# Rotary attention: neighbouring rows exchanged by DMA from a ScalarE copy, and the last maximum by a reduction along an axis

### What is the reference?

```python
def rotate_half(x):
    x1 = x[..., ::2]; x2 = x[..., 1::2]
    return jnp.stack((-x2, x1), axis=-1).reshape(x.shape)
def apply_rope(t):
    ...
    return t * cos + rotate_half(t) * sin
...
q, k, v = (split_heads(q), split_heads(k), split_heads(v))   # 16 heads of 64
q = apply_rope(q)
k = apply_rope(k)
k = jnp.concatenate([pm, k], axis=2); v = jnp.concatenate([pm, v], axis=2)
scores = jnp.einsum('bhid,bhjd->bhij', q, k) * scale
scores = jnp.where(causal, scores, jnp.finfo(scores.dtype).min)
attn = jax.nn.softmax(scores, axis=-1)
out = jnp.einsum('bhij,bhjd->bhid', attn, v)
return out.transpose(0, 2, 1, 3).reshape(b, n, heads * dim_head) @ w_out.T
```

### What does the change do?

VectorE's `stream_shuffle` goes. ScalarE copies the projection from PSUM into `raw` (`keep_raw`), and SyncE issues two transfers for each projection, each of 64 rows of 2 KB, that write the odd rows of `raw` into the even rows of `swapped` and the other way round (`swap_rows`). GpSimd multiplies what has landed and adds it to VectorE's product. The product now goes straight into `rot`, which gets two buffers, as does `swapped`; `raw` has one. TensorE's next projection waits for `raw_kept`, ScalarE's copy, which itself waits for VectorE's multiplication of the same projection. In a slot ScalarE makes the copy of the queries' projection ahead of the first exponential, that of the keys' behind it. The maximum of the last query tile over 512 columns goes into column 5 of `mx`, beside column 4, and a reduction over the two columns replaces the `tensor_tensor`.

```diff
@@ -775,17 +775,18 @@
...
-        ab=sb("ab",[P,2,T]) if rope else None
-        rot=sb("rot",[P,1 if rope else 2,T])
+        swapped=sb("swapped",[P,2,T]) if rope else None; raw=sb("raw",[P,T]) if rope else None
+        rot=sb("rot",[P,2,T])
         PH=sb("PH",[P,2,PCOLS],F16); PL=sb("PL",[P,2,PCOLS],F16); P32=sb("P32",[P,2,2,PM+T])
         ao=sb("ao",[P,NP_,2,T],F16) if rope else sb("ao",[P,NP_,T]); o32=sb("o32",[P,QT,2,DH]); inv=sb("inv",[P,2,QT])
-        mx=sb("mx",[P,2,5]); mparts=sb("mparts",[P,QT,P],BF16)
+        mx=sb("mx",[P,2,6]); mparts=sb("mparts",[P,QT,P],BF16)
...
+        raw_kept,swapped_in=[sem(n) for n in "raw_kept,swapped_in".split(",")]
         tail_in=[sem(f"tail_in{i}") for i in range(4)] if rope else None
...
@@ -795,7 +796,7 @@
         block=ctx.enter_context(nc.Block())
         def batch(it,n): return (it*BPI+n//NP_)%NB
         def h_of(n): return hT[:,(n//NP_)%HB]
-        def rot_of(j): return rot[:,0 if rope else j%2]
+        def rot_of(j): return rot[:,j%2]
         def head(h): return slice(h*DH,(h+1)*DH)
         def by_head(x): return x.rearrange("p (h d) -> p h d",h=2)
         @block.tensor
@@ -803,7 +804,7 @@
             pe.wait_ge(cleared,6)
             def project(it,j):
                 n,what=divmod(j,2); m=n%NP_
-                pe.wait_ge(evac,it*2*S+j)
+                pe.wait_ge(raw_kept if rope else evac,it*2*S+j)
                 if what==0:
                     pe.wait_ge(added[0],batches_out(it,n-2))
                     if m==0:
@@ -891,7 +892,7 @@
             def outputs(it,n,m,pairs):
                 if pairs[0]==0:
                     pe.wait_ge(o_low if rope else o_kept,it*S+n+1)
-                    if m==0: pe.wait_ge(evac,it*2*S+2*(n+3)+2)
+                    if m==0: pe.wait_ge(raw_kept if rope else evac,it*2*S+2*(n+3)+2)
                 for q in pairs:
                     if rope:
                         for i,(wpart,opart) in enumerate(((0,0),(1,0),(0,1))):
@@ -954,28 +955,25 @@
             dve.wait_ge(cleared,6)
             def rotate(it,j):
                 n,what=divmod(j,2)
-                if rope:
-                    if j: dve.wait_ge(summed,it*2*S+j)
-                    dve.wait_ge(proj,it*2*S+j+1)
-                    nc.vector.tensor_tensor(ab[:,0],pj[:,:],c_.tab[:,0],ALU.mult)
-                    nc.vector.stream_shuffle(ab[:,1],pj[:,:],[i^1 for i in range(32)]).then_inc(evac,1)
+                if j>1: dve.wait_ge(lo,it*2*S+j-1)
+                dve.wait_ge(proj,it*2*S+j+1)
+                if rope: nc.vector.tensor_tensor(rot_of(j),pj[:,:],c_.tab[:,0],ALU.mult).then_inc(evac,1)
                 else:
-                    if j>1: dve.wait_ge(lo,it*2*S+j-1)
-                    dve.wait_ge(proj,it*2*S+j+1)
                     nc.vector.tensor_scalar(rot_of(j),pj[:,:],c_.bias(batch(it,n),what,n%NP_),c_.gate(batch(it,n),n%NP_),ALU.add,ALU.mult).then_inc(evac,1)
             def maxima(it,n,g):
                 dve.wait_ge(s_done,it*S*NG+n*NG+g+1)
                 at=0
                 for qt in GROUPS[g]:
                     w_=min(key_columns(qt),T)
-                    i=nc.vector.tensor_reduce(out=mx[:,:,qt:qt+1],in_=s_ps[:,:,at:at+w_],axis=X_AX,op=ALU.max); at+=w_
+                    top=5 if rope and qt==QT-1 else qt
+                    i=nc.vector.tensor_reduce(out=mx[:,:,top:top+1],in_=s_ps[:,:,at:at+w_],axis=X_AX,op=ALU.max); at+=w_
                 if rope and GROUPS[g]==(QT-2,): i=nc.vector.tensor_reduce(out=mx[:,:,4:5],in_=s_ps[:,:,at:at+PM],axis=X_AX,op=ALU.max)
                 i.then_inc(maxed,1)
             def split_max(it,n):
                 base=(it*S+n)*(2 if rope else 1)
                 dve.wait_ge(maxed,it*S*NG+n*NG+NG)
                 if rope:
-                    nc.vector.tensor_tensor(mx[:,:,3:4],mx[:,:,3:4],mx[:,:,4:5],ALU.max).then_inc(m_step,1)
+                    nc.vector.tensor_reduce(out=mx[:,:,QT-1:QT],in_=mx[:,:,4:6],axis=X_AX,op=ALU.max).then_inc(m_step,1)
                     dve.wait_ge(m_step,base+1)
                 if n: dve.wait_ge(m_turned,it*S+n)
                 hi_,lo_=[mparts[:,:,:].rearrange("p q (h d) -> p h q d",h=2)[:,:,:,part] for part in range(2)]
@@ -1043,11 +1041,17 @@
                 def tail_rows(b,n):
                     rows=c_.tails[bass.ds(b,1),:,n%NP_].rearrange("a m part h d -> (a m) part h d")
                     sp.dma_start(V[0:PM,n%4,QT,:,:,0:DH],rows).then_inc(tail_in[n%4],16)
+                def swap_rows(it,j):
+                    sp.wait_ge(raw_kept,it*2*S+j+1)
+                    for r in range(2): sp.dma_start(swapped[r::2,j%2],raw[1-r::2,:]).then_inc(swapped_in,16)
+                def rope_slot(it,s):
+                    if s>=1:
+                        sp.wait_ge(pv_done,it*S*QT+s*QT)
+                        tail_rows(batch(it,s+3),s+3)
+                    swap_rows(it,2*(s+2))
+                    swap_rows(it,2*(s+2)+1)
                 for n in range(4): tail_rows(0,n)
-                with loop(nc,sp,NB//BPI) as it:
-                    for n in range(4,S+4):
-                        sp.wait_ge(pv_done,it*S*QT+(n-3)*QT)
-                        tail_rows(batch(it,n),n)
+                slots(rope_slot,sp)
                 for i in range(4): sp.wait_ge(tail_in[i],16*(NB*NP_//4+1))
         else: c_.select(nc,block,ctx,hi)
         @block.scalar
@@ -1062,6 +1066,11 @@
             def keep_max(it,n):
                 act.wait_ge(m_turned,it*S+n+1)
                 nc.scalar.activation(mT[:,:],mtp[:,0:T],ACT.Copy).then_inc(m_copied,1)
+            def keep_raw(it,j):
+                act.wait_ge(evac,it*2*S+j+1)
+                if j: act.wait_ge(swapped_in,32*(it*2*S+j))
+                if j>1: act.wait_ge(summed,it*2*S+j-1)
+                nc.scalar.activation(raw[:,:],pj[:,:],ACT.Copy).then_inc(raw_kept,1)
             def exps(it,n,t):
                 act.wait_ge(st_done,it*S*QT+n*QT+t+1)
                 if n: act.wait_ge(pv_done,it*S*QT+(n-1)*QT+t+1)
@@ -1093,7 +1102,9 @@
                 if s>=0: keep_max(it,s)
                 if new_batch(s): high_tokens(it,s+3)
                 if s>=-1: high_values(it,s+1)
+                keep_raw(it,2*(s+2))
                 if s>=0: exps(it,s,0)
+                keep_raw(it,2*(s+2)+1)
                 if s>=1: keep_outputs(it,s-1)
                 if s>=0: exps(it,s,1)
                 high(it,2*(s+2))
@@ -1115,12 +1126,11 @@
         @block.gpsimd
         def _(pool):
             def turn(it,j):
-                pool.wait_ge(evac,it*2*S+j+1)
-                nc.gpsimd.tensor_tensor(ab[:,1],ab[:,1],c_.tab[:,1],ALU.mult).then_inc(turned,1)
+                pool.wait_ge(swapped_in,32*(it*2*S+j+1))
+                nc.gpsimd.tensor_tensor(swapped[:,j%2],swapped[:,j%2],c_.tab[:,1],ALU.mult).then_inc(turned,1)
             def sum_up(it,j):
-                if j: pool.wait_ge(lo,it*2*S+j)
                 pool.wait_ge(turned,it*2*S+j+1)
-                nc.gpsimd.tensor_tensor(rot_of(j),ab[:,0],ab[:,1],ALU.add).then_inc(summed,1)
+                nc.gpsimd.tensor_tensor(rot_of(j),rot_of(j),swapped[:,j%2],ALU.add).then_inc(summed,1)
             def low(it,j):
                 n,what=divmod(j,2)
                 pool.wait_ge(hi,it*2*S+j+1)
```

### What does the profiler show before the change?

How to read it: one execution, slowest core, us unless ns; L and a number is a source line. 1 busy time by engine, 2 the same in 40 slices (tenths; PEclk the granted TensorE clock), 3 DMA queues, 4 the chain that set the end, 5 groups by cost and what they waited for, 6 DMA issues and landing times. The chain is left out here.

```text
span 3885.8 us, 143648 instructions
## 1 busy us (share of the span) xinstructions
PE 3168.8 (82%) x58952; PEld 2406.2 (62%) x58952; DVE 2272.2 (58%) x6737; ACT 1688.4 (43%) x5145; POOL 1213.8 (31%) x1528
## 2 busy tenths in 40 slices
PE   8577668888988888559986799999999979999571
PEld 5445368888888888535532466666666667777451
DVE  4457744444444444368866788898888845555223
ACT  2149433333333333247743455555555534444230
POOL 0022410000000000023320555655555644444332
PEclk9789855555555555589998899999999955555786
DMA  4011010000000000011101000000000011010336
GB/s 130 0 43 51 6 44 25 14 25 14 19 20 14 25 14 25 5 34 24 24 1 51 2 2 3 3 2 3 2 3 2 3 57 35 30 35 26 104 101 172
DMA packets 112968, 115.96 MB, mean 30 GB/s; under 512 B 55041, under 2 KB 96458, under 8 KB 112371
## 3 DMA queue, kind: packets, MB, share of 16 engines
q1 hardware_dynamic: 104674, 87.36, 7.9%
q0 software_dynamic: 7824, 21.46, 1.5%
HBM read 79.65 MB, written 29.13 MB: 28 GB/s over the span
## 5 line engine op out<-in xcount | busy, mean ns | idle before, releaser
L660 PE MATMUL banks<-hp,whp 128*128 128x8 f16 x24576 | 741.4, 168 | 117.7 <-DVE hp L727 117.7
L660 PEld LDWEIGHTS banks<-hp,whp 128*128 128x128 f16 x24576 | 697.7, 104 | 178.6 <-DVE hp L727 169.6
L693 ACT ACTIVATE ig<-banks 128x32 f32<-128x32 f32 x512 | 101.2, 198 | 577.2 <-PE banks L660 577.2
L722 DVE SCALAR_TENSOR_TENSOR carry<-ig 128x16 f32<-128x16 f32 x512 | 92.5, 181 | 424.9 <-ACT ig L693 424.9
L630 POOL COPY HT<-hist 128x128 f32 x64 | 21.3, 408 | 986.3 <-DVE hp L732 986.3
L1720 PE MATMUL rnn_banks<-rnn_hp,rnn_whp 128*128 128x8 f16 x6144 | 286.3, 171 | 37.6 <-ACT rnn_hp L1778 15.9
L1069 ACT ACTIVATE att_PH<-att_stp 128x1024 f16<-128x1024 f32 (+3 forms) x258 | 183.4, 711 | 301.3 <-PE att_stp L871 301.3
L1720 PEld LDWEIGHTS rnn_banks<-rnn_hp,rnn_whp 128*128 128x128 f16 x6144 | 248.9, 107 | 104.7 <-ACT rnn_hp L1778 74.9
L638 PE MATMUL banks<-xs,wxp 128*128 128x64 f16 x3168 | 263.8, 241 | 0.0
L1128 POOL TENSOR_TENSOR att_QK<-att_rot,att_QK 128x512 f16<-128x512 f32 x133 | 185.4, 1394 | 243.4 <-ACT att_QK L1061 243.4
L988 DVE TENSOR_TENSOR att_PL<-att_P,att_PH 128x1024 f16<-128x1024 f32 (+3 forms) x257 | 236.0, 957 | 0.5 <-issue 0.2
(11 more groups left out here) (583 smaller groups left out, 7767.7 us busy)
## 6 DMA issues: line engine op xcount, KB each, us to landing
gen_w<-in_L_cond_W_dram SPq DMA_DIRECT2D x32, 512.0 KB
exp_xt<-expert_rows_scratch SPq DMA_DIRECT2D x80, 129.0 KB
edge_cb<-cols_scratch SPq DMA_DIRECT2D x16, 512.0 KB, 3.6
XT<-expert_found_scratch SPq DMA_DIRECT2D x16, 512.0 KB, 4.9
mod_xn<-in_x_dram SPq DMA_DIRECT2D x8, 512.0 KB
XT<-in_xT_dram SPq DMA_DIRECT2D x1, 4096.0 KB
out_dram<-exp_ob SPq DMA_DIRECT2D x64, 64.0 KB, 2.2
attw_st<-in_L_attn_w_qkvT_dram SPq DMA_DIRECT2D x6, 512.0 KB
```

The source lines that it names most:

```text
L660: last=nc.tensor.matmul(out, whp[:,wpart,k,col:col+128], hp[:,k,hpart], start=False,stop=True,skip_group_check=True)
```

### How long did it take before?

| | |
|---|---|
| time before, median of 3 runs | 3890.47 us (3887.66 to 3893.08) |
| the profiled execution, its own time | 3887.78 us |
| span of the profile | 3885.8 us |
| rotary attention, first to last use of the rotation | 2150.4 to 3103.7 us |
| in 2400 to 2640 us: TensorE busy | 222.32 us of 240 |
| VectorE busy | 203.60 us |
| ScalarE busy | 134.70 us |
| GpSimd busy | 138.31 us |
| granted TensorE clock there | 1.00 of full speed |
| VectorE L960, multiplication by cosines, mean | 682 ns |
| ScalarE L1061, rounding of the sum, mean | 622 ns |
| ScalarE L1069, the 1024-wide exponential, in two following slots | starts at 2420.68 and 2434.67 us |

### Did it help?

The edit cost 2.3% of the run time.

| | before | after |
|---|---|---|
| time, median of 8 runs | 3891.34 us | 3978.55 us (3974.43 to 3988.30) |
| span of the profile | 3885.8 us | 3972.9 us |

The ratio is 1.023, with a 95% interval of 1.0219 to 1.0242: the kernel became 87 us slower.

A forecast was written before the change was run, and what follows sets the result against it. VectorE paced the 14.0 us attention slots; after losing 1.9 us there, a 13.5 us round through the exchange would limit them. Saving 0.5 to 0.7 us over 64 slots, 32 to 45 us, gave 3853 us, between 3822 and 3892.

The forecast's parts named there:

- The transfers take about 2.5 us before GpSimd can go on.: Exchange in the attention stage: a 64 KB transfer lands in 2.2 us; for two of 128 KB, 2.5 us was estimated.
- The rival case on the slow side: Attention exchange: transfers of 4 us or more, round 15 us, about 1 us lost per slot, about 3950 us; slower had 0.17.
- A slot takes 14.0 us now, the new round 13.5 us, so 0.5 to 0.7 us are saved.: Attention's 64 slots: the longer path through the exchange limits each slot, leaving 32 to 45 us saved over the stage.
- back to the multiplication of the keys: End of the round: transposed scores lead back to the keys' projection after 2.8 us; hand-overs in the round add 0.4 us.
- the round would become the limit: Attention slots: the 13.5 us path between multiplications of the keys' projection, not VectorE's 12.1 us, would limit a slot.
- GpSimd's work stays.: Attention slots: GpSimd's work was taken as unchanged, with product 1.27, low parts 1.49 and 1.16, sum 1.87 us.
- VectorE's at 12.1 us: Attention slot: VectorE's time after the change, with 1.9 us per slot removed by dropping two shuffles and shortening the maximum.
- VectorE sets the pace, and the reduction of the last maximum saves 0.47 us per slot: Attention slots before: VectorE idles under 2 us; combining the two maxima falls from 625 to 158 ns.
- ScalarE's copies fit into its idle time.: Attention slots: ScalarE's two added copies of 0.6 us fit into idle time before its exponentials.

### Why was the prediction wrong?

I had predicted 3853 us (3822 to 3892), faster; measured were 3978.55 us, 2.3% slower. A slot is one of the 64 turns of the attention's pipeline, and a plain slot one of the 57 intervals without output projections. The round is the way from one multiplication of the keys' projection to the next: copy, transfers, GpSimd's product, low part of the queries, sum, rounding, low part of the keys, transposed scores, projection.

**The main cause.** The exchange by DMA makes GpSimd begin its product 2.7 us (median) after ScalarE's copy of the projection. Its operations on SBUF then fall beside VectorE's subtractions on SBUF, and the two engines hold each other up. VectorE's large subtractions grew from 267.3 to 346.3 us over the stage, and two 8-element instructions from 251 and 239 ns to 819 and 712 ns, 1.8 us per slot in all with the maximum's 0.47 us taken off, which is more than the 1.45 us of the shuffles taken away. This work stands on the round, which became the limit of a slot and grew with it to 14.7 us. With VectorE's subtractions left out and reductions that read one tensor in their place, and with the transfers and the wait for them kept, there are no such collisions (GpSimd's product fell from 1464 to 1269 ns), and that brought the kernel to 3912.3 us (1.0041 of before); letting GpSimd multiply the copy itself without waiting, with the transfers still running, brought it to 3900.1 us (1.0019); both together to 3895.1 us (1.0005). The two gains, 1.9 and 2.1%, come to 2.25% together and not to 4%. That fits one mechanism, a late start that costs time mostly through the collisions. By itself it would also fit two costs above one common next limit. But without collisions the exchange costs 1.0% (1.0041 against 0.9942), and with them 2.6% (1.0230 against 0.9974), each time against the kernel with the shuffle and the new form of the last maximum, so 1.6 of the 2.6% appear only where the exchange and the collisions meet.

**"The transfers take about 2.5 us before GpSimd can go on."** Close in the median, 2.7 us, but 20 of 134 took over 3.5 us. The rival case on the slow side, transfers of 4 us or more, a round of 15 us and 3950 us, had the right direction and nearly the right round, and the wrong reason for it.

**"A slot takes 14.0 us now, the new round 13.5 us, so 0.5 to 0.7 us are saved."** This step failed, in both of its numbers. I took 14.0 us from a single slot; the mean of the 57 plain ones is 13.23 us, as the trace before could have shown. Already by my own round, 13.5 us, a slot would have been 0.27 us longer, 15 us in all. And the round came out at 14.7 us. Its steps, read from the timelines, means of the 57 plain slots in us:

| step | predicted | kernel after | after, without collisions |
|---|---|---|---|
| multiplication and copy | 1.35 | 1.29 | 1.29 |
| the copy's wait between the two | none | 0.39 | 0.71 |
| copy's end to GpSimd's product | 2.5 | 3.13 | 2.94 |
| product | 1.27 | 1.70 | 1.27 |
| product's end to sum (low part of the queries) | 1.49 | 1.41 | 1.07 |
| sum | 1.87 | 1.35 | 1.27 |
| rounding and low part of the keys | 1.81 | 1.83 | 1.77 |
| pauses around the rounding | in the last row | 0.13 | 0.26 |
| back to the multiplication of the keys | 2.8 + 0.4 | 3.50 | 2.92 |
| round | 13.5 | 14.7 | 13.5 |

That the round would become the limit was right as far as the traces tell. In the kernel before, ScalarE's rounding began 0.88 us (median) after GpSimd's sum had ended, so the round had slack; in the kernel after it begins 0.03 us after. The collisions lengthen three of its steps, product, low part of the queries and the way back, by 1.35 us. Without collisions the plain slot took 13.51 us and the pause was 0.19 us, so the round is nearly closed there too. That the sum of 13.5 us is met there is in part luck: it had the low part and the sum 1.0 us too long, and the transfers and the copy's wait 1.15 us too short. Which of the three steps, or which of the two engines' delays, weighs most was not taken apart. With GpSimd's wait taken away the pause was 0.92 us and the slot 13.41 us, so another limit lies right below.

**"GpSimd's work stays."** The amount does (540.0 us of work before, 549.3 us after, over the 64 intervals), its place does not. The sum took GpSimd's operations at their stretched times from one slot and VectorE's at 12.1 us without asking what they would meet 2.7 us later. The 625 ns of a two-element `tensor_tensor`, against 158 ns for a reduction just as small, and GpSimd's low parts of 1.49 and 1.16 us in one slot were the sign of these collisions in the rows I had.

**"VectorE sets the pace, and the reduction of the last maximum saves 0.47 us per slot", 30 us.** Alone it brought 10 us (ratio 0.9974). The maximum fell to 159 ns, but the next small instruction rose from 251 to 620 ns, as it inherited the wait for GpSimd. And VectorE is not the only limit: with its subtractions replaced in the same way, the kernel before only reached 3874.5 us, and VectorE waited 50.9 us for ScalarE's last exponentials. TensorE was busy 94% of the stage there, 850.9 of 901.8 us.

**"ScalarE's copies fit into its idle time."** In part. Two buffers for the copy changed nothing (3978.6 us), but VectorE waits 31.2 us (2200 to 3150 us) for ScalarE's copy of the turned outputs, which stands behind the copy of the keys' projection and had no such wait before. TensorE in turn waits 45.2 us for VectorE's multiplication of these outputs ahead of the next values, 3.5 us before. With neither collisions nor GpSimd's wait the kernel is at 1.0005, against 0.9942 for the kernel with the shuffle and no collisions, though VectorE has no shuffle there. Of these 0.53 us per plain slot (13.43 against 12.90) 0.30 us belong to the seven slots in which TensorE's clock fell for some 3 us (15.6 us each, the other fifty 13.13). TensorE had waited 1.6 to 2.4 us for that multiplication just before each fall, so the clock's part hangs on this wait. Whether the other 0.23 us are the copies' place in ScalarE's list, TensorE's wait for them, or the copy's wait for the transfers before it (34 us in 2200 to 3050 us) was not taken apart.

### What carries over to other kernels?

Where GpSimd and VectorE both work on SBUF, their operations have a place in time as well as a length: before moving GpSimd's work by some microseconds, look up which VectorE operations with two SBUF inputs will lie beside it, and whether either engine's operations stand on the round that is about to become the limit. A tiny VectorE instruction that took hundreds of nanoseconds (625 ns for two elements) was waiting for GpSimd here, and taking it out passed the wait to the next one (251 to 620 ns). A slot's length is to be taken as the mean over all slots before a predicted round is held against it.

### What did the runs show of the hardware?

- Two-input VectorE subtractions on SBUF of 1024 elements took 1269 ns before and 1740 ns after, at the same work; a reduction that reads one SBUF tensor of that size took 1209 ns, in the kernel before and in the kernel after alike. GpSimd's product was 1464 ns among the two-input operations and 1269 ns without them.
- An 8-element `tensor_scalar` from SBUF to SBUF took 819 ns on average in the kernel after, and 187 ns in the form of a reduction. In the slot shown it took 0.92 us and ended within 0.04 us of the GpSimd operation that had been running when it began.
- The transfers from SBUF to SBUF, two for each projection and 38 GB/s in sum, lengthened no instruction that can be seen: without collisions GpSimd's product takes 1269 ns and VectorE's 1024-wide reduction 1209 ns with them and without them. The landing took 2.0 us for 128 KB as listed, no more than 2.1 us for the 64 KB stores of the same profile.
- In the kernel after TensorE's granted clock fell from 1.00 to 0.50 four times, at 2415 us for example for about 3 us, after TensorE had stood still for 1.69 us. In the kernels with the shuffle it stayed at 1.00 over all 64 intervals.
